# A graph network's edge table copied over 80 partitions in 25 chunks with four buffers, instead of over 125 in 10 chunks with two

## The diff under test

The copy is laid over 80 partitions with 625 edges each, in 25 chunks of 25 edges, through four buffers. Three loads are issued ahead of the first store, and load `n + 3` waits for the store of chunk `n - 1`. The loads of the sort's keys stay on 125 partitions.

```diff
-CHUNK = 40
+CHUNK, AP_, AW = 25, 80, 625
...
-        rows_a, ew_a, dst_a = k_.sb("rows_a", [R0, 2, CHUNK, EW]), k_.sb("ew_a", [R0, W0]), k_.sb("dst_a", [R0, W0], I32)
-        a_got, a_put, ends_got, filled = k_.sems("a_got", 2), k_.sems("a_put", 2), k_.sem("ends_got"), k_.sem("filled")
+        AB = 4
+        rows_a, ew_a, dst_a = k_.sb("rows_a", [AP_, AB, CHUNK, EW]), k_.sb("ew_a", [AP_, AW]), k_.sb("dst_a", [AP_, AW], I32)
+        a_got, a_put, ends_got, filled = k_.sems("a_got", AB), k_.sems("a_put", AB), k_.sem("ends_got"), k_.sem("filled")
...
-            attributes = w["edge_attr_128"].rearrange("(p t) c -> p t c", p=R0)
-            whole = ea.rearrange("(p t) c -> p t c", p=R0)
+            attributes = w["edge_attr_128"].rearrange("(p t) c -> p t c", p=AP_)
+            whole = ea.rearrange("(p t) c -> p t c", p=AP_)
+            CHUNKS = AW // CHUNK
...
-            load(0)
-            load(1)
+            for n in range(AB - 1):
+                load(n)
             act.wait_ge(ends_got, 32)
-            for n in range(W0 // CHUNK):
-                s, at = n % 2, slice(n * CHUNK, (n + 1) * CHUNK)
-                act.wait_ge(a_got[s], 16 * (n // 2 + 1))
+            for n in range(CHUNKS):
+                s, at = n % AB, slice(n * CHUNK, (n + 1) * CHUNK)
+                act.wait_ge(a_got[s], 16 * (n // AB + 1))
...
-                if n + 2 < W0 // CHUNK:
-                    act.wait_ge(a_put[s], 16 * (n // 2 + 1))
-                    load(n + 2)
-            for s in range(2):
-                act.wait_ge(a_put[s], 16 * (W0 // CHUNK // 2))
+                following = n + AB - 1
+                if following < CHUNKS:
+                    if n >= 1:
+                        act.wait_ge(a_put[following % AB], 16 * (following // AB))
+                    load(following)
+            for s in range(AB):
+                act.wait_ge(a_put[s], 16 * len(range(s, CHUNKS, AB)))
```

More of the change, by code:

```diff
@@ L406, in _ @@
         def _(act):
-            attributes = w["edge_attr_128"].rearrange("(p t) c -> p t c", p=R0)
-            whole = ea.rearrange("(p t) c -> p t c", p=R0)
+            attributes = w["edge_attr_128"].rearrange("(p t) c -> p t c", p=AP_)
+            whole = ea.rearrange("(p t) c -> p t c", p=AP_)
+            CHUNKS = AW // CHUNK
             def load(n):
-                act.dma_start(rows_a[:, n % 2, :, 0:C], attributes[:, n * CHUNK:(n + 1) * CHUNK, :]).then_inc(a_got[n % 2], 16)
-            act.dma_start(ew_a[:, :], w["edge_weight"].rearrange("(p t) -> p t", p=R0)).then_inc(ends_got, 16)
-            act.dma_start(dst_a[:, :], w["dst"].rearrange("(p t) -> p t", p=R0)).then_inc(ends_got, 16)
-            load(0)
-            load(1)
+                act.dma_start(rows_a[:, n % AB, :, 0:C], attributes[:, n * CHUNK:(n + 1) * CHUNK, :]).then_inc(a_got[n % AB], 16)
+            act.dma_start(ew_a[:, :], w["edge_weight"].rearrange("(p t) -> p t", p=AP_)).then_inc(ends_got, 16)
+            act.dma_start(dst_a[:, :], w["dst"].rearrange("(p t) -> p t", p=AP_)).then_inc(ends_got, 16)
+            for n in range(AB - 1):
+                load(n)
             act.wait_ge(ends_got, 32)
-            for n in range(W0 // CHUNK):
-                s, at = n % 2, slice(n * CHUNK, (n + 1) * CHUNK)
-                act.wait_ge(a_got[s], 16 * (n // 2 + 1))
+            for n in range(CHUNKS):
+                s, at = n % AB, slice(n * CHUNK, (n + 1) * CHUNK)
+                act.wait_ge(a_got[s], 16 * (n // AB + 1))
                 nc.scalar.activation(rows_a[:, s, :, C], ew_a[:, at], ACT.Copy)
```

## The computation

```python
h = relu(layernorm(x)); x = x + attention_over_edges(h, src, dst, edge_weight)   # softmax over all edges, summed by src
h = relu(layernorm(x)); x = x + gat(h, src, dst)                                 # softmax by target, summed by dst
h = relu(layernorm(x)); x = x + mlp(concat(h, mean_by_src(edge_attr_128), u))    # three layers with batch norm
h = relu(layernorm(x)); x = x + linear(concat(h, mean_by_src(h[dst])))
```

## Baseline

| what | value |
|---|---|
| time, median of 3 runs | 5282.81 us (5282.71 to 5296.06) |
| profiled execution, own time | 5274.98 us |
| its span in the profile | 5273.2 us |
| share of the span busy: PE, DVE, ACT, POOL | 64%, 53%, 43%, 40% |
| bytes moved by DMA | 1049.37 MB, 199 GB/s over the span |

### Its profile

The page is one execution under the profiler, slowest core; times in us unless marked ns, Lnnn a source line. Parts: engine busy times, 40 slices in busy tenths (PEclk is TensorE's granted clock), DMA queues, the critical chain, the costliest instruction groups (busy, mean ns, idle before and its releaser), DMA issues. The chain is left out here.

```text
span 5273.2 us, 94339 instructions
## 1 busy us (share of the span) xinstructions
PE 3389.4 (64%) x17044; PEld 2693.7 (51%) x17045; DVE 2808.1 (53%) x8482; ACT 2285.2 (43%) x5433; POOL 2092.9 (40%) x2221
## 2 busy tenths in 40 slices
PE   0100477666664998766899917767767656676666
PEld 0100233335553787666899905555542235555655
DVE  6920566654444433777555575557765456662222
ACT  0000244445553565666200003358865457774443
POOL 0000477767775333222577704300000012227777
PEclk9999689997676999999655559999999989996666
DMA  2232399998885888777433308756659976665554
GB/s 91 107 116 102 117 294 298 299 284 262 253 256 161 264 284 262 234 237 236 136 108 108 107 19 274 244 167 179 177 148 358 319 221 220 217 208 168 154 152 123
DMA packets 772677, 1049.37 MB, mean 199 GB/s; under 512 B 107078, under 2 KB 594679, under 8 KB 771226
## 3 DMA queue, kind: packets, MB, share of 16 engines
q1 hardware_dynamic: 571874, 580.50, 35.7%
q10 hardware_dynamic: 129626, 283.20, 15.4%
q0 software_dynamic: 70976, 183.89, 12.4%
HBM read 576.22 MB, written 471.02 MB: 199 GB/s over the span
## 5 line engine op out<-in xcount | busy, mean ns | idle before, releaser
L839 ACT ACTIVATE n_hid<-n_x,n_nb,n_rs 128x128 f32<-128x128 f32 x1564 | 655.2, 482 | 369.8 <-DVE n_nb L832 335.2
L812 DVE BATCH_NORM_STATS2 n_st<-n_x 128x6 f32<-128x128 f32 x1564 | 353.7, 282 | 183.6 <-DMA n_x<-in_x_dram 174.4
L791 PE MATMUL l_ps<-l_m,l_hot 128*128 x1568 | 342.5, 394 | 165.3 <-DVEq L777 164.6
L2234 POOL DMA_INDIRECT l_m<-all_P,l_pay x391 | 386.3, 988 | 127.0 <-issue 94.2
L1112 PE MATMUL sc_ps<-sc_q,sc_hot_t 128*128 x1568 | 322.8, 376 | 174.2 <-ACTq L1093 173.9
L954 PE MATMUL n_ps_o<-all_wall,n_hidt 128*128 128x400 f32 (+1 forms) x782 | 328.8, 562 | 154.2 <-DVE n_o L972 153.9
L1480 POOL DMA_INDIRECT gf_f<-all_feat,gf_pay x392 | 376.1, 960 | 126.0 <-issue 119.1
L932 POOL DMA_INDIRECT n_ea<-all_ea_by_edge,n_idx x392 | 372.0, 949 | 133.3 <-issue 119.1
L1053 POOL DMA_INDIRECT sc_kv<-all_kv,sc_pay x392 | 373.2, 952 | 120.0 <-issue 116.0
L791 PEld LDWEIGHTS l_ps<-l_m,l_hot 128*128 128x128 f32 x1568 | 303.5, 291 | 204.8 <-issue 204.1
L1112 PEld LDWEIGHTS sc_ps<-sc_q,sc_hot_t 128*128 128x128 f32 x1568 | 286.4, 268 | 211.1 <-issue 210.6
(11 more groups left out here) (377 smaller groups left out, 7713.6 us busy)
## 6 DMA issues: line engine op xcount, KB each, us to landing
all_kv<-n_o SPq DMA_DIRECT2D x130, 396.0 KB, 3.6
all_sums<-bs_y ACTq DMA_DIRECT2D x98, 514.0 KB, 4.3
n_x<-in_x_dram SPq DMA_DIRECT2D x260, 192.0 KB, 2.5
n_x<-all_x SPq DMA_DIRECT2D x260, 192.0 KB, 2.5
mlp_z<-all_turned SPq DMA_DIRECT2D x260, 192.0 KB, 4.1
all_turned<-mlp_y ACTq DMA_DIRECT2D x260, 192.0 KB, 4.1
sc_q<-all_q SPq DMA_DIRECT2D x98, 272.0 KB, 5.0
all_q<-n_o SPq DMA_DIRECT2D x130, 204.0 KB, 4.2
```

The lines of the kernel that those rows point to most:

```text
L791: nc.tensor.matmul(ps[:, bass.ds(node[q], width)], hot[:, h, q, :], flat[:, bass.ds(tile[q], width)], start=False, stop=True, skip_group_c ...
L812: ins = nc.vector.bn_stats(self.st[0:p, h, k, :], x[0:p, k, :])
L839: ins = self.nc.scalar.activation(out[0:s.p, k, :], x[0:s.p, k, :], ACT.Relu, bias=self.nb[0:s.p, s.h, k:k + 1], scale=self.rs[0:s.p, s.h, ...
L2234: pool.indirect_dma_start(m[:, e % RING, :], None, t["P3"], bass.IndirectOffsetOnAxis(ap=pay[:, e:e + 1].bitcast(U32), axis=0)).then_inc(g ...
```

## Measured

Faster: a run takes 4.4% less time than it did.

| what | before | after |
|---|---|---|
| time, median of 4 runs each | 5286.43 us (5282.71 to 5296.06) | 5058.61 us (5049.73 to 5060.96) |
| ratio, with its 95% interval | | 0.9563 [0.9545, 0.9582] |
| profiled execution, own time and span | 5274.98 and 5273.2 us | 5060.96 and 5059.1 us |
| busy PE, DVE, ACT, POOL | 64%, 53%, 43%, 40% | 67%, 55%, 45%, 41% |
| bytes moved by DMA, rate over the span | 1049.37 MB, 199 GB/s | 1049.37 MB, 207 GB/s |

What follows compares the result with a forecast made beforehand. The prediction took the copy, on about five DMA engines, to bound the sort's stage. From 5283 us it took 211 for the stage's end and 5 for earlier keys, giving about 5067 us, range 5045 to 5095 us.

Steps and rivals of the forecast that it cites:

- The stage is bound by the copy, not by the sort: Sort's stage: it waits some 210 us for the copy; the end passes to the sort, about 306 for 516.9 us.
- 125 partitions are dealt to five engines and 80 to sixteen: Copy: 125 partitions seem dealt to 5 engines, fully busy at 107 GB/s in all; 80 can be dealt evenly to 16.
- Sixteen engines at the rate of the five, so 52 MB in about 150 us: Copy: if each engine keeps its rate, the copy starting at 26 us ends near 185 us; about 200 GB/s suffices.
- The deep queue lets the waits not matter: Copy: four buffers keep about two chunks queued while a load waits for a store, so waits should not matter.
- The keys come 5 to 12 us earlier: Sort's start: last keys, at 57.4 us after a 17.2 us wait, come 5 to 12 us earlier, moving the whole sort.
- A few us lost for VectorE beside denser traffic: Sort on VectorE: an allowance of a few us against the gain, for running beside denser DMA traffic.
- Later stages are untouched: Stages after the sort's stage: claimed to stay as they were, with no gain or loss.
- The other side, a copy limited by its one issuing queue and so some 480 us long: Copy: its one issuing queue limits it, fifteen more chunks cost 2 us each, about 5310 us; chance of slower 0.02.

## Looking back

### Why the prediction was right

The main cause is the number of DMA engines that the copy gets. Over 125 partitions it ran on about five (30.0% of sixteen engines' time, 107 GB/s), and its last packets ended at 515.5 us, some 215 us after the sort's last store was issued; over 80 partitions it runs on all sixteen (281 GB/s) and ends at 223.2 us, before the sort does. So the stage that ended at 516.9 us in the trace ends at 288.4 us. Those 228.5 us are about the gain of 227.8 us in the medians. With the layout over 80 partitions alone, and two buffers as before, the kernel took 5050.6 us; with four buffers and chunks of 25 edges over the old 125 partitions it took 5264.1 us, in one run. The layout makes the gain.

**The stage is bound by the copy, not by the sort: right.** In the trace before, the next stage started 216.9 us after the sort's last store was issued; in the trace after, 2.7 us. The difference, 214.2 us, is the first term. It was forecast at 211 us, with an estimate of 6 us from the sort's last store to the next stage where 2.7 us are measured.

**125 partitions are dealt to five engines and 80 to sixteen: right.** Laid over 100 partitions, the copy filled 62.4% of sixteen engines' time, which is ten engines' worth, at 180 GB/s, and the kernel took 5084.2 us, in one run. The packets in flight at once in the traces were five, ten to eleven, and sixteen or more for 87%, 87% and 94% of the time from 60 to 200 us over 125, 100 and 80 partitions. Five, ten and sixteen are the largest numbers up to sixteen that divide 125, 100 and 80. The Trainium skill's page "DMA: Bandwidth & Descriptors" states, in the section on why a DMA increments its semaphore by 16, that a DMA runs on the largest number of engines up to sixteen that divides the slowest dimension on both of its sides, which here are the partitions. The three shares agree with it (30.0%, 62.4% and full).

**Sixteen engines at the rate of the five, so 52 MB in about 150 us: too optimistic, and harmless.** The step was that each engine keeps its rate. It did not: 107 GB/s over five is 21.4 GB/s each, 180 over ten is 18.0, and 281 over sixteen is 17.6. The copy issued its last store at 214.0 us and had moved its bytes by 223.2 us, not by 185 (itself 9 us more than the 26 + 150 of its own sum). As it had until 283 us, this cost nothing: the wide margin, and not the rate, made the step come out.

**The deep queue lets the waits not matter: true, but it was not needed.** With two buffers the copy ran at 209 GB/s, against 281, and issued its last store at 272.1 us; the sort still ended the stage, at 286.1 us. The forecast had asked for 200 GB/s, and 209 just meets it: the copy's last packets ended at 277.8 us, 3 us ahead of the sort's first store.

**The keys come 5 to 12 us earlier, because 3 MB of copy loads on more engines stand beside them in place of 5 MB: the wait is right, its size too small, its reason right only in part.** They came 13.1 us earlier (44.28 against 57.41 us) and moved the whole sort by that. They do wait for the copy: when the copy's loads were held until the keys had landed, the keys were used at 34.9 us, so the copy's traffic still costs 9.4 us of the sort's start. But neither the MB queued nor the number of engines alone sets the wait. With four buffers and chunks of 25 edges over 125 partitions, 4.8 MB were queued on the same five engines, and the keys were used at 47.6 us, 9.9 us earlier than before; over 100 partitions and ten engines, with 3.8 MB queued, at 49.2 us. In the first of these and in the kernel before, about one copy packet ran for each packet of the keys, with 2.6 KB in a copy packet against 5.1 KB. The shorter packets are thus the likely cause of most of the 13.1 us; they were not changed alone.

**A few us lost for VectorE beside denser traffic: not there.** From the last keys to the first store the sort took 239.0 to 239.1 us in all six kernels traced (before, after and the four variants), at 107 GB/s and at 281.

The sum of the trace is 214.2 + 13.1 + 1.1 = 228.5 us after rounding; the 1.1 us is the sort's six store issues, which took 2.3 us where they took 3.4. Forecast were 216 us in all. All three terms had been put too low: the time behind the sort's last store (3 us), the keys (8 us over the net 5 us allowed) and the issues, which the forecast left out (1 us).

**Later stages are untouched: the medians bear it out, the profiled pair needs care.** The spans of the two profiled executions differ by only 214.1 us, because everything behind the stage took 4770.7 us in the one after and 4756.3 us in the one before (the span less the start of the next stage). The profiled execution before was itself 11.5 us shorter than the median of its kernel, and the one after 2.4 us longer. In the other traces the same code took 4761.0 us (80 partitions with two buffers), 4763.1 (125 partitions with four), 4766.6 (100 partitions) and 4770.1 (keys held ahead of the copy). So it scatters by 14 us in no clear order, and the medians, which gained 227.8 us, show no such loss. Whether some of it follows from the earlier start is left open.

**The other side, a copy limited by its one issuing queue and so some 480 us long:** it did not happen. The same queue fed 281 GB/s with chunks of 1 MB.

### What to carry to other kernels

When a transfer is slow, look at the share of sixteen engines that its queue fills while it runs alone. A share near 5/16 with the rate flat says that the engines it was given are full, and deeper buffering gives little: with smaller chunks it moved the end of this stage by 17.7 us, where the layout moved it by 228. Lay such a table out over a number of partitions that sixteen divides, even if fewer partitions are then used; 80 was the one tried here. And once the background copy is off the path, stop tuning it: what counts next is what it does to the foreground's first loads, here 9.4 us, and for these the length of the copy's packets seems to count more than the bytes that it has queued.

### What had not been expected of the hardware

An engine's rate fell as more engines took part: 21.4, 18.0 and 17.6 GB/s each at five, ten and sixteen engines. The packets differ too. A load of the copy writes runs of 512 bytes into its buffer, and over 80 partitions 38,737 of 40,262 packets are under 2 KB; over 125 and 100 partitions only 30 of 1,892 and 193 of 6,040 are. The packets alone do not explain the rate. With chunks of 25 edges over 125 and over 100 partitions most packets were between 2 and 8 KB in both (3,397 of 3,948 and 4,863 of 6,040), and yet the rate was 21.8 GB/s each on five engines (109 / 5) and 18.0 on ten. The cause was not looked for further.

Where a small load and the copy shared five engines, they took turns by packets and not by bytes: 403 and 422 packets of the copy ran beside the 390 of the sort's keys, with 5.1 KB in a copy packet in the kernel before and 2.6 KB with four buffers and chunks of 25 edges over the same 125 partitions. The keys were used 9.9 us earlier with the shorter packets, though nearly as many bytes were queued beside them (4.8 and 5.1 MB).
